# Causal mask added by VectorE as it takes the maxima, output projection and routing scores in plain float32 products

## What was changed

In the maxima of the causal attention, PE no longer adds the mask to the last chunk of a row tile with a second product (the identity times the mask). DVE adds it instead: where one reduction took the maximum of both heads' chunk, there are now two operations, one for each head, that add a slice of a wider mask tile to the scores in PSUM, write the sum back there and keep the row's smallest negated value. Chunks that lie wholly under the diagonal are reduced as before.

The output projection takes the rows of two tiles (2 x 64 columns) in one transpose, without a split into high and low, and multiplies them in plain float32 by a block diagonal weight that serves two tiles at once; a last odd tile uses half of it. The sums of a part (6 or 3 tiles) come in one bank and are added to the residual by one DVE operation. The routing scores are one plain float32 product of 8 columns for each tile, in one bank for a part, and DVE reads them from there without a copy. The list of turns and BEHIND are new.

```diff
-        above = sb("above", [P, P], FR)
+        above = sb("above", [P, HALF])
...
-        side_s = sb("side_s", [P, 2, CW], FR)
-        vo_s, wo_s, rw_s = (side_s[:, :, C * i:C * i + 256] for i in range(3))
+        vo_s = sb("vo_s", [P, 2, 256], FR)
+        wo_s = sb("wo_s", [P, P])
+        rw_s = sb("rw_s", [P, NE])
...
@@ out_tensor, maxima @@
-                            last = j == count - 1
                             m = pe.matmul(PS[:, k, 0:wide], qT[:, p, tile(t)], kT[:, g, wide * j:wide * j + wide],
-                                          start=True, stop=not last)
-                            if last:
-                                off = t * P - wide * j
-                                diag = P if t < NT - 1 else wide - off
-                                m = pe.matmul(PS[:, k, off:off + diag], identr[:, :], above[:, 0:diag],
-                                              start=False, stop=True)
+                                          start=True, stop=True)
...
@@ post_tensor @@
-            def rows(part, w, turned, counted, reader):
-                for i in part.pairs:
-                    t0, m = PAIRS[i]
-                    k = vr.next()
-                    banks.fill(k, reader, upto(reader, i + 1))
-                    for t in range(t0, t0 + m):
-                        if t % 3 == 0:
-                            pe.wait_ge(turned, upto(turned, t // 3 + 1))
-                        last = both(pe, PS[:, k, 256 * (t % 2):256 * (t % 2) + 256], (fT[:, tile(t)],) * 2,
-                                    (w[:, 0, :], w[:, 1, :]))
-                    last.then_inc(counted, 1)
...
+                for i in part.pairs:
+                    t = min(PAIRS[i][0], NT - 2)
+                    m = pe.transpose(PS[:, k, tile(i - part.pairs[0])], flat3(hn_y[:, t:t + 2, :]), ident[:, :])
+                m.then_inc(o_turned, 1)
...
+                for i in part.pairs:
+                    t0, two = PAIRS[i]
+                    at = part.t0 + i - part.pairs[0]
+                    m = pe.matmul(PS[:, k, C * (t0 - part.t0):C * (t0 - part.t0 + two)], oT_y[:, tile(at)],
+                                  wo_s[:, P - C * two:P], start=True, stop=True)
+                m.then_inc(o_proj, 1)
...
+                for t in range(part.m):
+                    m = pe.matmul(PS[:, k, NE * t:NE * t + NE], f(fT[:, tile(part.t0 + t)]), rw_s[:, :], start=True, stop=True)
+                m.then_inc(r_proj, 1)
...
@@ out_vector, maxima @@
-                        dve.tensor_reduce(dst, PS[:, k:k + 2, 0:(wide if t else P)], AX.X, ALU.max, negate=True)\
-                            .then_inc(bs_max, 1)
+                        if j < count - 1:
+                            dve.tensor_reduce(dst, PS[:, pair[0]:pair[0] + 2, 0:wide], AX.X, ALU.max, negate=True)\
+                                .then_inc(bs_max, 1)
+                        else:
+                            off, wide = t * P - wide * j, (wide if t else P)
+                            for g, k in enumerate(pair):
+                                m = dve.tensor_tensor_reduce(PS[:, k, 0:wide], PS[:, k, 0:wide],
+                                                             above[:, CW - off:CW - off + wide], -1.0, 3.4e38,
+                                                             ALU.add, ALU.min, accum_out=dst[:, g:g + 1])
+                            m.then_inc(bs_max, 1)
...
@@ post_vector @@
-                dve.wait_ge(bv_rows, upto(bv_rows, part.chunks[-1] + 1))
-                yield from split(o_split)
...
-                    dve.tensor_tensor(R1[:, t0:t0 + m, :], o[:, :, 0:C], R1[:, t0:t0 + m, :], ALU.add).then_inc(o_rows, 1)
+                dve.tensor_tensor(R1_p, o, R1_p, ALU.add).then_inc(o_rows, 1)
...
-                    dve.tensor_copy(lg[:, t0:t0 + m, :], o[:, :, 0:NE]).then_inc(r_rows, 1)
...
-                step(dve.tensor_reduce(st_p[5], lg_p, AX.X, ALU.max))
+                step(dve.tensor_reduce(st_p[5], o, AX.X, ALU.max))
...
-                dve.tensor_tensor(lg_p, lg_p, spread(st_p[5], NE), ALU.subtract).then_inc(r_in, 1)
+                dve.tensor_tensor(lg_p, o, spread(st_p[5], NE), ALU.subtract).then_inc(r_in, 1)
...
@@ the order of the turns (its eight lines are all new, first lines shown) @@
-            "w1 x2 u1 w1 u1 v2 w1 u2 x1 w1 y2 x1 u1 x1 u1 x1 u1 v1 x1 w1 x2 w1 x1 y1 u1 w1 x1 u2 y1 u1 w1 u5 "
+            "v2 u2 x2 w1 u4 w1 u2 x1 w1 u2 w1 x1 u1 x1 v1 w1 u1 x1 w1 x1 v1 w1 x2 u1 v1 u2 w1 u3 v1 u1 v1 u1 "
...
-        BEHIND = {"x": 0, "u": 20, "y": 76, "v": 75, "w": 61}
+        BEHIND = {"x": 0, "u": 45, "y": 77, "v": 84, "w": 70}
```

More of the change, by code:

```diff
@@ L259, in early_fusion_kernel @@
         bv_rows = sem("bv_rows", 3)
[L261 to L265, removed]
+        o_turned = sem("o_turned", 2)
+        o_cols = sem("o_cols", 2)
+        o_proj = sem("o_proj", 2)
+        o_rows = sem("o_rows", 2)
         norm_sum_y = sem("norm_sum_y", 2)
@@ L270, in early_fusion_kernel @@
         f_cols = sem("f_cols", 3)
-        r_proj = sem("r_proj", 5)
-        r_rows = sem("r_rows", 5)
+        r_proj = sem("r_proj", 2)
         r_in = sem("r_in", 2)
@@ L463, in first_loads @@
             load(a_c[:, :], prelu_a.broadcast_to([P, 1]), "tok")
-            sp.wait_ge(p_set, 2)
+            sp.wait_ge(p_set, 3)
             sp.dma_start(H[0:LAST, NTI, :], txt[0:1, :, :].rearrange("a t f -> (a t) f")).then_inc(x_in, 16)
@@ L507, in first_sets @@
             put(H[:, NTI, :], 0.0)
-            put(f(side_s[:, :, :]), 0.0)
+            put(above[:, 0:CW], 0.0)
+            put(f(vo_s[:, :, :]), 0.0)
             put(qkv_f, 0.0)
             put(f(xb[:, T_IMG:TP]), 0.0)
+            put(wo_s[:, :], 0.0)
             put(kp[:], 0.0)
@@ L557, in first_weights @@
                 dve.tensor_scalar(fold_a[hs, 0:1], ident[hs, C * h + C - 1:C * h + C], -1.0, None, ALU.add)
-            dve.wait_ge(p_set, 4)
+            dve.wait_ge(p_set, 5)
             dve.wait_ge(p_pe, 2)
@@ L646, in setup_vector @@
             dve.tensor_copy(identr[:, :], ident[:, :])
-            dve.tensor_copy(above[:, :], above_f).then_inc(p_consts, 1)
+            dve.tensor_copy(above[:, CW:HALF], above_f).then_inc(p_consts, 1)
             yield "consts"
@@ L657, in setup_vector @@
             parts(dve, qkv_s, slice(0, 256), qkv_f)
-            parts(dve, wo_s, slice(0, C), PS[:, k, P:P + C])
-            parts(dve, rw_s, slice(0, NE), PS[:, k, 256:256 + NE]).then_inc(p_heads, 1)
+            for h in range(2):
+                hs = slice(C * h, C * h + C)
+                dve.tensor_copy(wo_s[hs, hs], PS[hs, k, P:P + C])
+            dve.tensor_copy(rw_s[:, :], PS[:, k, 256:256 + NE]).then_inc(p_heads, 1)
             yield "heads"
@@ L1393, in post_tensor, with idle @@
             vr = Lender(banks, "v", b)
-            def rows(part, w, turned, counted, reader):
-                for i in part.pairs:
-                    t0, m = PAIRS[i]
-                    k = vr.next()
-                    banks.fill(k, reader, upto(reader, i + 1))
-                    for t in range(t0, t0 + m):
-                        if t % 3 == 0:
-                            pe.wait_ge(turned, upto(turned, t // 3 + 1))
-                        last = both(pe, PS[:, k, 256 * (t % 2):256 * (t % 2) + 256], (fT[:, tile(t)],) * 2,
-                                    (w[:, 0, :], w[:, 1, :]))
-                    last.then_inc(counted, 1)
+            def idle(part):
+                for _ in part.pairs[1:]:
                     yield "project"
@@ L1411, in post_tensor @@
                 yield "norm"
-                pe.wait_ge(o_split, upto(o_split, 2 * part.n + 2))
+                pe.wait_ge(bv_rows, upto(bv_rows, part.chunks[-1] + 1))
+                k = vr.next()
+                banks.fill(k, o_cols, upto(o_cols, part.n + 1))
+                for i in part.pairs:
+                    t = min(PAIRS[i][0], NT - 2)
+                    m = pe.transpose(PS[:, k, tile(i - part.pairs[0])], flat3(hn_y[:, t:t + 2, :]), ident[:, :])
+                m.then_inc(o_turned, 1)
                 for c in part.chunks:
-                    k = vr.next()
-                    banks.fill(k, o_cols, upto(o_cols, c + 1))
-                    turned3(pe, k, lambda t: f(hi_lo_of(hi_lo_y, t)), c).then_inc(o_turned, 1)
                     yield "turn"
-                yield from rows(part, wo_s, o_cols, o_proj, o_rows)
+                k = vr.next()
+                pe.wait_ge(o_cols, upto(o_cols, part.n + 1))
+                banks.fill(k, o_rows, upto(o_rows, part.n + 1))
+                for i in part.pairs:
[4 more added lines that the diff above has]
+                m.then_inc(o_proj, 1)
+                yield "project"
+                yield from idle(part)
                 for _ in range(8):
@@ L1427, in post_tensor @@
                     yield "turn"
-                yield from rows(part, rw_s, f_cols, r_proj, r_rows)
+                k = vr.next()
```

(45 more changed lines are left out.)

## The program it belongs to

```python
h = _rmsnorm(x, ln1_w)                                   # 4 query heads, 2 key heads of 16, rope
scores = jnp.einsum('bhtd,bhsd->bhts', q, k) / jnp.sqrt(jnp.float32(HD))
scores = jnp.where(causal[None, None], scores, jnp.float32(-1e+30))
att = jax.nn.softmax(scores, axis=-1)
y = jnp.einsum('bhts,bhsd->bhtd', att, v).transpose(0, 2, 1, 3).reshape(Bx, Tx, Cx)
x = x + y @ wo.T                                         # output projection
flat = _rmsnorm(x, ln2_w).reshape(-1, Cx)
probs = jax.nn.softmax(flat @ router_w.T, axis=-1)       # routing scores, 8 experts
tp, ti = jax.lax.top_k(probs, TOPK)                      # the two best, then renormalised
out = sum over e of weights[:, e:e+1] * ((silu(flat @ w1[e].T) * (flat @ w3[e].T)) @ w2[e].T)
```

## Baseline

| | us |
|---|---|
| median of the runs | 1388.65 |
| the profiled execution's own time | 1390.31 |
| its span | 1388.6 |
| PE busy | 1264.9 (91%) |
| PE weight loads (overlap PE) | 924.0 (67%) |
| DVE busy | 951.5 (69%) |
| ACT busy | 726.4 (52%) |
| POOL busy | 606.5 (44%) |

### One profiled run, no edit

How to read it: one execution, slowest core, us unless ns; L and a number is a source line. 1 busy time by engine, 2 the same in 40 slices (tenths; PEclk the granted TensorE clock), 3 DMA queues, 4 the chain that set the end, 5 groups by cost and what they waited for, 6 DMA issues and landing times.

```text
span 1388.6 us, 22776 instructions
## 1 busy us (share of the span) xinstructions
PE 1264.9 (91%) x8011; PEld 924.0 (67%) x8011; DVE 951.5 (69%) x2107; ACT 726.4 (52%) x1456; POOL 606.5 (44%) x624
## 2 busy tenths in 40 slices
PE   4686989899998999999999999999999999998876
PEld 3464657676776767676776767677676767666554
DVE  2444766796759867697658967597668967598253
ACT  3333356554665456554656456564656446552642
POOL 1601441466217651457216662367315652262244
PEclk9988999999999999999999999999999999999998
DMA  5100000320013100230012200230002200130032
GB/s 163 36 0 9 1 1 1 82 89 14 10 36 96 54 9 1 76 92 18 9 36 85 64 9 1 59 99 27 9 20 91 75 9 1 47 105 26 9 100 83
DMA packets 65384, 60.81 MB, mean 44 GB/s; under 512 B 30456, under 2 KB 64184, under 8 KB 65272
## 3 DMA queue, kind: packets, MB, share of 16 engines
q1 hardware_dynamic: 64120, 55.17, 13.9%
q10 hardware_dynamic: 1152, 4.19, 0.9%
HBM read 56.79 MB, written 2.55 MB: 43 GB/s over the span
## 4 chain that ended last, share of the span: by engine, by line
PE 63%; DVE 13%; issue 7%; ACT 6%; POOL 5%; DMA 4%; SPq 2%; POOLq 0%; DVEq 0%; ACTq 0%
PE PS L698 13%; PE PS L699 11%; PE PS L1326 6%; PE PS L1382 6%; PE PS L1364 5%; PE PS L837 4%; PE PS L759 4%; PE PS L1469 4%; PE PS L693 4%; DMA ring_y<-w_rows 3%; DVE ring_y L1820 2%; DVE nmp_y L1618 2%; ACT ring_y L1519 2%; POOL ring_y L1931 2%; DVE region L1169 2%
## 5 line engine op out<-in xcount | busy, mean ns | idle before, releaser
L1931 POOL TENSOR_TENSOR ring_y<-ring_y 128x384 f32<-128x384 f32 (+3 forms) x264 | 271.8, 1045 | 202.6 <-DVE ring_y L1820 139.6
L1519 ACT ACTIVATE ring_y<-PS 128x668 f32<-128x668 f32 (+5 forms) x288 | 182.2, 669 | 88.5 <-PE PS L1364 87.8
L1584 ACT ACTIVATE ring_y<-PS 128x384 f32<-128x384 f32 (+3 forms) x264 | 124.2, 476 | 147.0 <-PE PS L699 140.1
L1279 POOL TENSOR_TENSOR ring<-ring,gT 128x512 f32<-128x512 f32 x128 | 162.8, 1291 | 84.9 <-ACT ring L912 84.2
L1618 DVE TENSOR_REDUCE nmp_y<-PS 128x2 f32<-128x736 f32 (+4 forms) x176 | 168.9, 990 | 40.6 <-PE PS L1331 21.7
L698 PE MATMUL PS<-fT,w_s 128*128 128x384 f32 (+2 forms) x528 | 184.9, 352 | 1.2 <-DVE ring_y L1820 0.8
L699 PE MATMUL PS<-fT,w_s 128*128 128x384 f32 (+2 forms) x528 | 173.7, 331 | 0.0
L1820 DVE TENSOR_TENSOR ring_y<-PS,ring_y 128x384 f32<-128x384 f32 (+3 forms) x264 | 136.8, 530 | 38.8 <-ACT ring_y L1584 35.2
L1326 PE MATMUL PS<-kT,qT 128*128 128x368 f32 (+5 forms) x480 | 144.0, 380 | 10.3 <-DVE ring_y L1820 5.5
L1364 PE MATMUL PS<-qT,kT 128*128 128x334 f32 (+2 forms) x576 | 138.0, 333 | 5.3 <-ACT ring_y L1519 3.3
L698 PE MATMUL PS<-qa,ka 128*128 128x384 f32 (+2 forms) x344 | 133.9, 391 | 1.2 <-ACT qb L941 0.6
(11 more groups left out here) (239 smaller groups left out, 2593.8 us busy)
## 6 DMA issues: line engine op xcount, KB each, us to landing
ring_y<-w_rows SPq DMA_DIRECT2D x48, 192.0 KB
ring_y<-w_rows SPq DMA_DIRECT2D x24, 167.0 KB
ring_y<-w_rows SPq DMA_DIRECT2D x16, 189.0 KB
ring_y<-w_rows SPq DMA_DIRECT2D x16, 186.0 KB
ring_y<-w_rows SPq DMA_DIRECT2D x16, 135.0 KB
ring_y<-w_rows SPq DMA_DIRECT2D x16, 132.0 KB
ring_y<-w_rows SPq DMA_DIRECT2D x16, 129.0 KB
qp<-in_L_tok_d_gamma_batched ACTq DMA_DIRECT2D x4, 512.0 KB, 4.4
```

The lines of the kernel that those rows point to most:

```text
L1279: pool.tensor_tensor(ring[:, n % 6, :], ring[:, n % 6, :], gT[:, n % NTI, half(n // NTI)], ALU.mult)\
L1519: act.activation(heads_of(u // 2)[0:key, :, p, keep:WIDTH[c]], PS[0:key, k:k + 2, keep:WIDTH[c]], ACT.Exp, scale=HD ** -0.5).then_inc(bx_e ...
L1584: act.activation(ring_y[0:GW[g], u % 4, 0:wide], PS[0:GW[g], k, 0:wide], ACT.Silu).then_inc(e_silu, 1)
L1931: pool.tensor_tensor(hid[0:gw, u % HIDS, 0:wide], ring_y[0:gw, u % 4, 0:wide], hid[0:gw, u % HIDS, 0:wide], ALU.mult)\
```

## Timing with the edit

New time over old: 1.0091, so slower.

The changed kernel took 1402.68 us (median of 20 runs, 1393.28 to 1411.5), the kernel before, beside it, 1389.28 us. The ratio is 1.0091, 95% interval 1.0077 to 1.0105: slower by 13 us, where 1303 us had been forecast.

The account below looks back on a forecast made before the run. TensorE was taken as the bound, with VectorE close behind. All of TensorE's net 128 us less busy time would give 1261 us; about two thirds was expected, giving 1303 us, range 1260 to 1360.

Parts of the forecast that it names:

- TensorE loses about 128 us of busy time: Net over mask products, projection matmuls and transposes removed, less two-tile and routing products added: about 128 us off TensorE.
- two thirds: Share of TensorE's 128 us expected to come off the kernel's time; all of it would give 1261 us.
- This adds about 24 us: Causal maxima: masking on VectorE adds about 24 us over 144 chunks; dropped splits, adds and copies return about as much.
- VectorE will end the waits: In busy middle stretches VectorE, not TensorE, ends the waits, so only about two thirds of the 128 us is gained.
- The way to a slower time: Masked minimum at half rate: 288 at 0.5 us more add 144 us to VectorE, near 1400 us; slower had chance 0.10.
- Lengthens the filling and the draining by 10 to 20 us: Start and end of the kernel: v and w start nine turns later, costing an estimated 10 to 20 us.

## Review

### Why the prediction was wrong

**The main cause.** The change was forecast at 1303 us and took 1402.68 us, 13 us more than before. What made it slower is that the new order of turns puts one VectorE add (128x288, both inputs in SBUF) under three GpSimd multiplications in SBUF: the add took 3.4 us instead of 0.45 us in six of the eight batches, VectorE's next operations came late, and TensorE stood idle for 2.5 us in such a batch, with the granted clock below full speed behind it. With one wait more on GpSimd, which keeps those multiplications behind the add, and nothing else changed, the kernel took 1380.53 us: the stall was worth 22 us, and without it the change is 0.7% faster than the kernel before. By estimate 13 to 15 us of the 22 are TensorE's wait itself (15.6 us for that bank in the changed kernel, 0.7 us with GpSimd's wait), and the rest is the clock: at a granted clock of 0.979 one execution of the changed kernel took 1393.28 us, where those with the wait took 1377.87 to 1381.95 us at 0.978 to 0.980.

**"TensorE loses about 128 us of busy time": mis-sized by a factor of four, and the step that put the forecast furthest off.** The mask products, the projections' matmuls and the added products had been priced at the busy time of their groups. The busy time of a group counts each matmul from its start to its end, and the next one starts long before that. The kernel before, on TensorE, in the maxima (start us, us):

```profile
606.51 0.22 PE L1331 MATMUL PS<-above,identr 128*128 128x128 f32 x1
606.57 0.39 PE L1326 MATMUL PS<-kT,qT 128*128 128x384 f32 x1
```

A mask product lasts 0.22 us, but TensorE starts the next matmul 0.06 us after it. Two matmuls of the projections before, and behind them six records of the routing's products after:

```profile
564.39 0.28 PE L698 MATMUL PS<-side_s,fT 128*128 128x256 f32 x1
564.50 0.28 PE L699 MATMUL PS<-side_s,fT 128*128 128x256 f32 x1
```

```profile
577.60 0.83 PE L1433 MATMUL PS<-rw_s,fT 128*128 128x8 f32 x6 [0.58 <-ACT fT L1550]
```

By the median distance from start to start over the trace, 0.06 us, the 288 mask products held TensorE for some 17 us, not 64, and the 288 matmuls of the two projections, at 0.118 us, for 34 us, not 76. For the added products the sum was some 7 us too low: a plain float32 product is two matmul records, so the routing's 144 records at 0.112 us take 16 us, and the output projection's 80 at 0.1 us on average take 8 us. With some 3 us for the 32 transposes TensorE is freed for an estimated 17 + 34 + 3 - 16 - 8 = 30 us. The forecast counted on two thirds of what TensorE is freed for, so this step alone made it some 65 us too low, of the 100 us between forecast and measurement. The stall is 22 us more. The last 12 or so no run assigns: without the stall 9 of the 30 us came through, a third and not two thirds. The narrow routing products, 8 columns instead of 256, save almost nothing: 16 us against 17. The Trainium skill, page "Perfetto Trace Analysis", section "Identifying the Most-Contended Engine", says that matmul busy time is not a good measure of how close TensorE is to its roofline, because pipelined instructions look smaller in the trace. It misleads here too, but the other way: with 0.22 us of record and 0.06 us to the next start, a group's busy time overstates what its matmuls hold.

**"This adds about 24 us" to VectorE, and as much is given back: right.** With the mask alone moved, VectorE's busy time rose from 951.5 to 971.5 us; with the projections alone it fell to 927.1 us; with both in the old order it was 947.7 us. The 986.3 us of the changed kernel came with the new order, and 18.7 us of the difference went with the one wait on GpSimd. Most of the 20 us that stayed are 14 copies of q and k that the new order also puts under GpSimd's multiplications: 1.2 and 1.5 us each instead of 0.35 and 0.25.

**"VectorE will end the waits": right in kind, but not through its amount of work.** The masked minima held banks that TensorE waited for, 10.4 us in all. With the mask alone moved to VectorE the kernel took 1390.02 us beside 1389.97: VectorE's 20 us more of work and TensorE's estimated 17 us less came out even; that they cancel one against the other is argued from the shares of the chain that ended last (VectorE 13% to 22%, TensorE 63% to 54%), not shown by a run. The wait that made the change slower was one stalled add.

**The way to a slower time had the right time and the wrong mechanism.** It gave 1400 us if the masked minimum ran at half the rate. It took 717 ns at 512 columns where 692 had been taken for it, and the mask moved alone cost nothing. That the time came out near 1400 us is chance.

**"Lengthens the filling and the draining by 10 to 20 us": wrong in sign.** They came out 7.6 us shorter, counted as the time ahead of a copy that every batch does once, in the first batch, and behind it, in the eighth. Between those two the kernel took 20.8 us more. The new order was judged by when its sides start, and not by which operations of VectorE and GpSimd it puts side by side.

**A second loss lies in the projections, and the new order hides it.** With the projections alone in the old order the kernel took 1397.33 us, 7.4 us more than before, since the routing scores' bank is held until a subtraction that comes 1.7 us after the reduction; with a copy that frees the bank, 1382.32 us. By estimate about 9 of these 15 us go with TensorE's wait for the bank (13.9 us in 8 waits without the copy), the rest with the granted clock, which had been 0.963 to 0.974 and was up to 0.976 with the copy. In the changed kernel TensorE never waits for that subtraction.

What stays open: whether the order of turns could be had without the collision and without the added wait, what the 14 copies that it still holds up cost in time, and why only a third of the freed time came through without the stall.

### What to carry to other kernels

Price a matmul that is taken out by the distance between starts, not by its group's busy time, which here was four times too much for a short one. Where an order of work is changed, look at what VectorE and GpSimd do in SBUF at the same time: one add of 0.45 us became 3.4 us and cost more than all that the change saved. And a reader taken out of a chain (the copy of the scores) may be the one that frees the buffer.

### What was not expected of the hardware

- A VectorE add with both inputs in SBUF waited through three back-to-back GpSimd multiplications (3.2 us of the 3.44 us), while VectorE operations that read one input from PSUM, such as the masked minima at 0.7 us for 512 columns, ran under GpSimd's work at their usual length.
- A plain float32 product of 8 columns costs two matmul records with 0.112 us from start to start of each, about as much for one record as a float32r matmul of 256 columns (0.118 us).
- The operation that adds, takes the minimum and accumulates has a read-out of its own, 0.14 us each time, which starts together with the operation behind it: 288 of them show 40 us of records, and VectorE's busy time rose by 20 us with the mask in all.
- The executions of the changed kernel differ mostly by the granted clock: the 20 took 1393.28 to 1411.5 us, a spread of 1.3%, at 0.967 to 0.98, and time multiplied by clock stays within 0.5% (1362.7 to 1369 us). With the projections alone that product is less than in the kernel before (1354 against 1362 us, medians), though the time is 7.4 us more.
